# V of the first three tiles in quarters of the weight block, and an earlier load of the branch's number

### What does this kernel compute?

```python
# D = 2048, 16 heads of 128, window 1024
h = layernorm(x)
q, k, v = split(h @ Wqkv, 3)
q, k = rope(rmsnorm(q)), rope(rmsnorm(k))
x = x + softmax(window_mask(q @ k.T / sqrt(128))) @ v @ Wo
x = x + ternary(layernorm(x)) @ (ternary(W) + rram).T
```

### What does the change do?

The number and the third tile of x are issued ahead of the small constants, the number ahead of x. V of tiles 0 to 2 is computed quarter by quarter into three banks in an order of its own; from tile 3 on a tile's V follows the transposes of the next tile, as before. ScalarE empties a bank three iterations behind instead of two.

```diff
@@ -28,7 +28,6 @@
           + [(9, V1, V2), (10, V2, V3), (11, V3, END)])
 HEADS = [12, 13, 14, 15, 0, 1, 2, 3, 4, 5, 6, 7, 8, 9, 10, 11]
 POS = {h: p for p, h in enumerate(HEADS)}
-VLAG = 1
 NSTEP = NH * NQ
 NFF = 64
 NFF_B = 48
@@ -260,15 +259,16 @@
         @block.sync
         def _(e):
             e.dma_start(out=bias[:], in_=bias_dram.ap()).then_inc(c_in[0], 16)
+            e.dma_start(out=role[:], in_=role_d).then_inc(c_in[4], 16)
             e.dma_start(out=xslot(0), in_=x_d[0:128, :]).then_inc(x_in[0], 16)
             e.dma_start(out=ident[:], in_=ident_dram.ap()).then_inc(c_in[1], 16)
             e.dma_start(out=xslot(1), in_=x_d[128:256, :]).then_inc(x_in[1], 16)
+            e.dma_start(out=xslot(2), in_=x_d[256:384, :]).then_inc(x_in[2], 16)
             e.dma_start(out=ones[:], in_=ones_dram.ap()).then_inc(c_in[2], 16)
             e.dma_start(out=qkw[:], in_=qkw_d).then_inc(c_in[3], 16)
-            e.dma_start(out=role[:], in_=role_d).then_inc(c_in[4], 16)
 
             e.wait_ge(w_in[0][2], 16)
-            for t in range(2, NT):
+            for t in range(3, NT):
                 if t >= 4:
                     e.wait_ge(ln_out, t - 3)
                 e.dma_start(out=xslot(t), in_=x_d[128 * t:128 * (t + 1), :]).then_inc(x_in[t % 4], 16)
@@ -434,22 +434,50 @@
             has_halo = e.value_load(role[0:1, 0:1])
 
 
-            for t in range(NT + VLAG):
+            def x_T(t):
+                e.wait_ge(ln_out, t + 1)
+                for d in range(16):
+                    if d == 0 and t >= 1:
+                        e.wait_ge(xt6_out, t)
+                    if d == 8 and t >= 1:
+                        e.wait_ge(xt7_out, t)
+                    m = e.transpose(psb[:, 6144 + 128 * d:6144 + 128 * (d + 1)], xln(t)[:, 128 * d:128 * (d + 1)], ident[:])
+                    if d == 7:
+                        m.then_inc(xt6_pe, 1)
+                m.then_inc(xt7_pe, 1)
+
+            def v_quarter(t, k):
+                if k == 0:
+                    e.wait_ge(xt6_out, t + 1)
+                    e.wait_ge(xt7_out, t + 1)
+                if t == 0:
+                    w_wait(0, k)
+                for d in range(4 * k, 4 * k + 4):
+                    m = e.matmul(bank(t), xlnT(d, 128 * t, 128), wslot(0)[:, 512 * d:512 * (d + 1)],
+                                 start=(d == 0), stop=(d == 15))
+                if k == 3:
+                    m.then_inc(pj_mm, 1)
+
+
+            x_T(0)
+            v_quarter(0, 0)
+            x_T(1)
+            v_quarter(1, 0)
+            v_quarter(0, 1)
+            v_quarter(1, 1)
+            x_T(2)
+            v_quarter(2, 0)
+            v_quarter(2, 1)
+            for k in (2, 3):
+                for t in range(3):
+                    v_quarter(t, k)
+            for t in range(3, NT + 1):
                 if t < NT:
-                    e.wait_ge(ln_out, t + 1)
-                    for d in range(16):
-                        if d == 0 and t >= 1:
-                            e.wait_ge(xt6_out, t)
-                        if d == 8 and t >= 1:
-                            e.wait_ge(xt7_out, t)
-                        m = e.transpose(psb[:, 6144 + 128 * d:6144 + 128 * (d + 1)], xln(t)[:, 128 * d:128 * (d + 1)], ident[:])
-                        if d == 7:
-                            m.then_inc(xt6_pe, 1)
-                    m.then_inc(xt7_pe, 1)
-                if t >= VLAG:
-                    e.wait_ge(xt6_out, t - VLAG + 1)
-                    e.wait_ge(xt7_out, t - VLAG + 1)
-                    v_group(0, t - VLAG, t - VLAG)
+                    x_T(t)
+                if t >= 4:
+                    e.wait_ge(xt6_out, t)
+                    e.wait_ge(xt7_out, t)
+                    v_group(0, t - 1, t - 1)
             for c in range(4):
                 for hh in range(4):
                     for g in range(2):
@@ -632,7 +660,7 @@
                 e.copy(dst, bank(g % 3)).then_inc(pj_free, 1)
 
 
-            for t in range(NT + VLAG + 1):
+            for t in range(NT + 3):
                 if t < NT:
                     e.wait_ge(ln_aggr, t + 1)
                     e.activation(out=std[:, t % 2:t % 2 + 1], in_=mv[:, 2 * (t % 2) + 1:2 * (t % 2) + 2], func=AF.Sqrt,
@@ -647,8 +675,8 @@
                         e.wait_ge(xt7_pe, t - 1)
                     e.activation(out=xln(t), in_=xslot(t), func=AF.Identity, scale=rs[:, t % 2:t % 2 + 1],
                                  bias=nmr[:, t % 2:t % 2 + 1]).then_inc(ln_out, 1)
-                if t >= VLAG + 1:
-                    v_evac(t - VLAG - 1)
+                if t >= 3:
+                    v_evac(t - 3)
 
             def rms_root(n, dst, scale, b):
                 e.wait_ge(ones_mm, n + 1)
```

### What does the profiler show before the change?

One profiled execution on the slowest core, in us unless ns is written; L12 is line 12 of the kernel. 1 busy time (PEld: TensorE's weight loads), 2 busy tenths in 40 slices (PEclk: granted clock), 3 DMA queues, 4 the chain that ended last, 5 costly groups with the idle time before them and its releaser, 6 DMA issues.

```text
span 1126.1 us, 20764 instructions; the slowest of 8 cores (1116.1 to 1126.1 us)
## 1 busy us (share of the span) xinstructions
PE 1049.7 (93%) x6924; PEld 555.7 (49%) x6924; DVE 740.0 (66%) x1286; ACT 467.9 (42%) x753; POOL 199.7 (18%) x212
## 2 busy tenths in 40 slices
PE   0998999999999998899999799999999899999998
PEld 0553444444444443344444466666666644444443
DVE  2782454578888775368883599999999666663111
ACT  1783333333333232111111599999999611110000
POOL 0020100000000000000000256666666400000000
PEclk9999999999999998999999799999999999999999
DMA  8988679753958687815101022554235260006222
GB/s 189 281 264 195 122 171 218 170 117 104 219 167 201 202 221 214 189 41 113 38 26 38 2 77 77 132 170 114 40 95 96 40 224 1 1 1 216 83 76 75
DMA packets 40747, 141.25 MB, mean 125 GB/s; under 512 B 5058, under 2 KB 9154, under 8 KB 36674
## 3 DMA queue, kind: packets, MB, share of 16 engines
q1 hardware_dynamic: 30658, 104.23, 28.8%
q0 software_dynamic: 9984, 35.66, 18.8%
HBM read 147.21 MB, written 26.21 MB: 154 GB/s over the span
## 4 chain that ended last, share of the span: by engine, by line
PE 72%; DMA 9%; issue 7%; DVE 6%; ACT 4%; SPq 1%; DVEq 0%; ACTq 0%; POOL 0%; POOLq 0%
PE ps L420 23%; PE ps L411 16%; PE ps L613 10%; PE ps L519 10%; PE ps L543 4%; PE ps L490 3%; DVE RW L864 3%; PE ps L557 3%; DMA RW<-wqkv 2%; DMA RC<-wfT 2%; DMA vhbm<-stg 2%; DMA role_s<-role 2%; ACT RW L710 1%; ACT RC L716 1%; PE ps L445 1%
## 5 line engine op out<-in xcount | busy, mean ns | idle before, releaser
L420 PE MATMUL ps<-RA,RW 128*128 128x512 bf16 x1536 | 337.0, 383 | 10.2 <-ACT sq L679 5.2
L420 PEld LDWEIGHTS ps<-RA,RW 128*128 128x128 bf16 x1536 | 151.1, 98 | 195.6 <-issue 17.6
L411 PE MATMUL ps<-RW,RA 128*128 128x512 bf16 x1024 | 227.4, 383 | 0.0
L864 DVE TENSOR_SCALAR_CACHE_REDUCE RW<-ps 128x1152 f32<-128x1152 f32 x128 | 173.3, 1354 | 36.5 <-PE ps L493 29.7
L411 PEld LDWEIGHTS ps<-RW,RA 128*128 128x128 bf16 x1024 | 100.4, 99 | 120.0 <-issue 4.7
L381 POOL TENSOR_SCALAR RW<-RW,rinv 128x1152 bf16<-128x1152 bf16 x86 | 105.3, 1224 | 180.1 <-DVE rinv L878 179.5
L490 PE MATMUL ps<-RB,RC 128*128 128x512 bf16 (+1 forms) x384 | 110.0, 334 | 20.7 <-DVE RW L864 10.3
L519 PE MATMUL ps<-RB,RC 128*128 128x512 bf16 x512 | 112.3, 379 | 0.0
L710 ACT ACTIVATE RW<-RW,negm 128x1152 bf16<-128x1152 f32 x86 | 108.5, 1262 | 0.0
L809 DVE TENSOR_TENSOR ps<-ps,sq 128x512 f32<-128x512 f32 x90 | 62.6, 696 | 64.9 <-ACT sq L679 64.8
L676 ACT ACTIVATE RB<-ps,qkw_s 128x512 bf16<-128x512 f32 x64 | 44.0, 687 | 139.8 <-PE ps L420 132.3
(11 more groups left out here) (98 smaller groups left out, 1171.2 us busy)
## 6 DMA issues: line engine op xcount, KB each, us to landing
RW<-wqkv POOLq DMA_DIRECT2D x48, 512.0 KB, 14.8
RB<-x_all SPq DMA_DIRECT2D x16, 1024.0 KB, 7.4
RB<-wfT SPq DMA_DIRECT2D x24, 512.0 KB, 6.1
RB<-rrT SPq DMA_DIRECT2D x24, 512.0 KB, 7.4
ffhbm<-stg SPq DMA_DIRECT2D x16, 512.0 KB, 8.7
RB<-wo POOLq DMA_DIRECT2D x16, 512.0 KB, 5.4
RA<-x_all SPq DMA_DIRECT2D x8, 1024.0 KB, 9.3
y<-sq SPq DMA_DIRECT2D x32, 256.0 KB, 2.2
```

The lines of the kernel that those rows point to most:

```text
L411: m = e.matmul(bank(g % 3), xlnT(d, 128 * t, 128), wslot(b)[:, 512 * d:512 * (d + 1)], start=(d == 0), stop=(d == 15))
L420: m = e.matmul(bank(g % 3), wslot(b)[:, 512 * d + 128 * hh:512 * d + 128 * (hh + 1)], xlnT(d, tok, 512), start=(d == 0), stop=(d == 15))
L864: e.tensor_scalar(out=sm(i), in0=scores(i), scalar1=-1.0, scalar2=None, op0=ALU.mult, op1=ALU.min, accum_out=negm[:, i % 4:i % 4 + 1]).the ...
```

### How long did it take before?

| | before |
|---|---|
| time, median of 3 (lowest to highest) | 1131.54 us (1129.95 to 1131.87) |
| profiled execution, its own time | 1127.66 us |
| its span (slowest core, number 6) | 1126.1 us |
| spans of the eight cores | 1116.1 to 1126.1 us |
| TensorE busy, matmuls | 1049.7 us (93%) |
| VectorE busy | 740.0 us (66%) |
| ScalarE busy | 467.9 us (42%) |
| GpSimd busy | 199.7 us (18%) |
| mean granted TensorE clock, core 6 | 0.986 |

### Faster or slower?

The edit cost 0.77% of the run time.

The changed kernel takes 1138.82 us (median of 6 runs, 1137.81 to 1143.66) against 1130.89 us for the kernel before, run beside it (6 runs). The ratio is 1.0077, 95% interval 1.0058 to 1.0095: slower by about 8 us.

A forecast was written before the change was run, and what follows sets the result against it. It took TensorE to be bound by what feeds it: tile 4's transposes start 2.2 us later (48.3 against 46.06) and nothing is recovered, giving 1133.7 us, range 1130.3 to 1137.0.

The forecast's parts named there:

- A tile's pipeline shift passes to the end: First Q group: its weights, landing at 110.75 us, are released by tile 12's normalisation, so a shift reaches the end.
- The quarter of tile 1 waits for tile 2: Early V: tile 1's quarters wait for copies made after tile 2's statistics, about 4.1 us behind tile 2, near 29.6 us.
- Tile 4's transposes wait for a copy and a normalisation with TensorE idle: After tile 3's transposes: tile 4's follow a copy and a normalisation later, 4.2 us, with TensorE idle in between.
- tile 2 lands near 25.5 us: Loads of x: tile 2, queued earlier and sharing the DMA with the weights, lands near 25.5 us instead of 30.08.
- The path behind tile 2: From tile 2's landing near 25.5 us through the quarters, ending at 44.0 us, to tile 4's transposes near 48.3 us.
- The shift at tile 4: Start of tile 4's transposes: near 48.3 us against 46.06 before, 2.2 us later.
- 4.4 us per tile after that, as before: After tile 4's transposes: both orders run at 4.4 us per tile, and nothing is recovered.

### Why was the prediction right in direction and wrong in size?

The main cause of the measured 8 us is the order on TensorE, which computes V of all three first tiles, twelve quarters, ahead of tile 3's transposes, where before only two tiles' V stood there. That pushes the pipeline of normalised tiles back: tile 3's transposes start 5.9 us later (medians of the cores, 40.8 to 46.7). With the new order on TensorE and ScalarE alone and the old loads the kernel took 1137.08 us, 0.72% more than before (0.45 to 0.99); with the new loads alone 1128.1 us, no change (-0.13%, -0.32 to +0.06). The changed kernel lost 0.77% (0.58 to 0.95).

**A tile's pipeline shift passes to the end: right.** Weight block 1 was expected to be released by tile 12's normalisation, so that a delay of the tiles reaches the first Q group. Its issue moved by 9.8 us (median of the cores, 80.7 to 90.5), and the Q matmuls that the chain waits for by 9.1 us on the slowest core (110.75 to 119.81).

**The quarter of tile 1 waits for tile 2: right.** VectorE and ScalarE copy a tile's transposes only after the next tile's statistics. TensorE waited 2.59 us for that copy on the slowest core.

**Tile 4's transposes wait for a copy and a normalisation with TensorE idle: right.** The gap was 3.35 us. With tile 3's transposes moved ahead of the last four quarters the gap was gone, tile 3's transposes started at 43.7 us (median) instead of 46.7, and the loss fell from 0.77% to 0.26% (0.08 to 0.45). So tile 3's place accounts for about two thirds of the loss.

**Failed: tile 2 lands near 25.5 us.** The prediction estimated that tile 2, queued ahead of the wait for the weights, would land 4.6 us earlier (25.5 instead of 30.08). Its statistics started at 29.2 us (median), 0.7 us earlier than before. Tiles 0 and 1 came 4 us later than before (12.6 and 22.8 us), which the prediction had not seen. The transposes of tile 1, put near 25.5 us, started at 29.1 us, against 29.7 before: the early number gave almost nothing. The path behind tile 2 was sized right: from its landing to tile 4's transposes the prediction had 22.8 us (25.5 to 48.3), and the slowest core took 23.1 (30.19 to 53.31). So the landing, 4.7 us after the estimate on that core, is nearly all of the 5.0 us by which tile 4 missed the forecast.

**The shift at tile 4: 2.2 us forecast, 7.25 measured.** The forecast counted from 46.06 us, the start on the core with the longest span; the slowest core of the changed kernel started at 53.31. By the medians of the eight cores the shift is 5.9 us (45.2 to 51.1).

**Failed: 4.4 us per tile after that, as before.** From tile 4's transposes to tile 5's it was 6.0 us on the slowest core (53.31 to 59.32), 1.6 us more than before (46.06 to 50.47); over the eight cores it was 1.3 to 2.8 us more. The granted clock in the 3.6 us behind the gap was 0.54, while TensorE had worked for 0.97 of the 4.30 us ahead of it; in the same place of the kernel before, with no gap, it was 1.00. The Trainium skill (TensorE: Matmul & The Clock Gate, Part 1) says that an engine left idle goes back to the lower clock state, 1.2 GHz, and that sustained work brings it to 2.4 GHz; the trace agrees, and the clock came back to 0.98 in the next 2.4 us. The prediction named the idle time but not what it does to the matmuls behind it.

**Not in the sum: the store ahead of the weights.** Banks are emptied three tiles behind, so ScalarE moves tile 9's V out only after it has normalised tile 12, and GpSimd stores that V before it issues weight block 1. From the end of tile 12's normalisation to that issue it is 1.54 us on all eight cores, against 0.55 us before (81.59 - 81.04): 1 us, read from the two traces and not tried by itself. The kernel before, in its chain of waits:

```profile
78.94 2.10 ACT RB L648
81.59 1.30 POOL RW L362 x3
```

Slowest core against slowest core, 7.25 us at tile 4, 1.6 us behind the gap and 1 us at the store make 9.8 of the 10.0 us by which weight block 1 was issued later (81.59 to 91.58). The prediction had 2.2 us for the first and nothing for the other two.

**What is left.** With tile 3 moved, the issue of weight block 1 is still 4.0 us later than before (84.7 against 80.7). 1 us of it is the store; 2.9 us are there already at tile 3's transposes (43.7 against 40.8), and stand in the traces as the late quarter of tile 1 and a second wait of 1.25 us for the copies of tile 2. These were not taken apart by a run of their own.

### What carries over to other kernels?

When an in-order engine both feeds a pipeline (transposes) and does the bulk work (matmuls), bulk work pulled forward is only free if the feeding instructions keep their places: ask for each next tile what it waits for, and leave enough work between two feeding steps to cover that chain (here 4.4 us from one tile's transposes to the next, with the copy and the normalisation between). Price an idle stretch of TensorE together with the matmuls behind it: here the transposes and V behind 3.35 us of it took 6.0 us instead of 4.4 on the slowest core, with the granted clock at 0.54 at first. Landing times read off one queue order do not carry over to another, so a gain that hangs on one needs a wide range.

### What did the runs show of the hardware?

A load of 4 bytes (the branch's number) issued ahead of the 1 MB tiles of x delayed them. With it second in the queue, tile 0's statistics started at 11.7 to 13.1 us on all cores in the four kernels that had it there; with it behind the small constants, at 7.7 to 9.0 us in the two others. Moving it alone was enough, and tile 1 came some 4 us later too, while the weights on the other queue moved more in the same time (1.04 MB against 0.77 in the first 14 us, on the slowest core of each). The Trainium skill (DMA: Bandwidth & Descriptors, Why a DMA increments its semaphore by 16 and not by 1) says that a transfer of a single scalar runs on one of the sixteen DMA engines; no run here shows whether that is the reason, and it stays open.

In its old place the number landed only at 24.29 us on the slowest core, and TensorE's first transposes waited for it until 23.8 to 25.5 us on the eight cores. That wait looked like 9 us to gain, and moving the number alone ahead of x changed the time by nothing that could be measured (ratio 0.9995, 0.9975 to 1.0014). The trace shows why: tiles 0 and 1 then landed later, and tile 2 still landed near 30 us, so its transposes started only with its normalisation, after 1.14 us without work on the slowest core (medians of the cores: 36.8 us, against 36.4 before).
